# Causal attention with wider score units and keys padded one split sooner; relative attention with the second head's frequencies first and ten fewer unread products

## The edit

In the causal attention, from the second group on, the two lowest query tiles take all four heads in one unit (6 units a group, not 8), with products over several heads' keys side by side; the third kind of the transposed units takes two heads in one bank (10 units a group, not 12). The first group's interleaved projections and unread products are placed at other units, and GpSimd does four, not five, splits before the last group's keys are padded. In the relative attention `frequencies(1)` goes ahead of `diagonal(0)`, and 20 unread products become 7; three are added in the causal attention.

```diff
-        NST = 3 * HG
-        PIECES = 5
+        NST = 5 * HG // 2
+        PIECES = (5, 4)
...
-        NS = 2 * NB
+        FIRST_UNITS = tuple((i, pair) for pair in (0, 2) for i in range(NB))
+        units_of = lambda g: FIRST_UNITS if g == 0 else ((0, 0), (1, 0), (2, 0), (2, 2), (3, 0), (3, 2))
+        heads_of = lambda g, i: HG if g > 0 and i < 2 else 2
+        units_before = lambda g: sum(len(units_of(n)) for n in range(g))
...
-        exp_bank = lambda n: ps[:, 4 + n % 2, :] if n < LAST else ps[:, (4, 5, 0, 3)[(n - LAST) % 4], :]
+        exp_bank = lambda n: ps[:, 4 + n % 2, :] if n < LAST else ps[:, (0, 3, 4, 5)[(n - LAST) % 4], :]
...
-            pair, n = divmod(u, 6)
-            return 2 * pair + n % 2, n // 2
+            pair, n = divmod(u, 5)
+            return (2 * pair + n % 2, n // 2) if n < 4 else (2 * pair, 2)
...
+        def keys_of(g, h, count, lo, hi):
+            slab = keys[g // 2].rearrange("p (s t) -> p s t", t=T)
+            at = (g % 2) * HG + h
+            return slab[:, at:at + count, lo:hi] if count > 1 else slab[:, at, lo:hi]
...  scores
-                w = max(i + 1, 2) * P
-                tile = slice(i * P, (i + 1) * P)
-                for n, bank in enumerate(score_banks(s)):
-                    h = 2 * pair + n
+                tile, banks = slice(i * P, (i + 1) * P), score_banks(s)[:1 if g > 0 and i == 0 else 2]
+                w = max(i + 1, 2) * P if g == 0 else (i + 1) * P
+                per_bank = heads_of(g, i) // len(banks)
+                for n, bank in enumerate(banks):
+                    h, out = first + n * per_bank, ps[:, bank, 0:per_bank * w]
...
-                        pe.matmul(ps[:, bank, 0:w], qst[g % 2][:, tile], keys[g * HG + h][:, 0:w], start=True, stop=False, skip_group_check=True)
-                for bank in score_banks(s):
-                    mm = pe.matmul(ps[:, bank, tile], k["ident_bf"], k["causal_bf"], start=False, stop=True, skip_group_check=True)
+                        pe.matmul(out, qst[g % 2][:, tile], keys_of(g, h, per_bank, 0, w), start=True, stop=False, skip_group_check=True)
+                for bank in banks:
+                    diagonal = ps[:, bank, 0:per_bank * w].rearrange("p (h c) -> p h c", c=w)[:, :, tile]
+                    mm = pe.matmul(diagonal, k["ident_bf"], k["causal_bf"].unsqueeze(1).broadcast_to([P, per_bank, P]), start=False, stop=True, skip_group_check=True)
...  key_scores
-                if g < NG - 1 or u < 2:
+                if g < NG - 1:
                     wait_past(pe, exp_ready, g * NST + u - 1)
-                elif u >= 4:
-                    pe.wait_ge(exp_ready, LAST + u - 3)
+                elif u >= 2:
+                    pe.wait_ge(exp_ready, LAST + max(u - 3, 0))
...
+                pieces = [(h, j, c) for j, c in PARTS[kind]] if kind < 2 else [(h + m, 2, m * 2 * P) for m in range(2)]
...  first group
-                for s in range(NS):
+                for s in range(len(FIRST_UNITS)):
                     scores(0, s)
-                    if s in (1, 4):
-                        project_queries(2 + s // 4)
-                    elif s in (2, 5):
-                        project_keys(2 + s // 4)
-                    elif s != 3:
+                    if s in (2, 6):
+                        project_queries(2 + s // 6)
+                    elif s in (3, 7):
+                        project_keys(2 + s // 6)
+                    else:
                         if s > 3:
-                            pe.wait_ge(kept, 3)
+                            pe.wait_ge(kept, 1)
                         keep_clock(pe, k, ps[:, 7, :], 3)
...  the next group's scores among this group's units
-                    if ahead and u in (2, 4, 5, 6, 7, 8):
-                        scores(p + 1, (2, 4, 5, 6, 7, 8).index(u) + 2)
+                    if ahead and u in (2, 4, 6, 7):
+                        scores(p + 1, (2, 4, 6, 7).index(u) + 2)
...  GpSimd
-                for _ in range(2 * PIECES):
+                for _ in range(2 * PIECES[g - 2]):
                     next(tasks, None)
-                pool.wait_ge(raw_split, PIECES * (g - 1))
+                pool.wait_ge(raw_split, sum(PIECES[:g - 1]))
...  relative attention
-            keep_clock(pe, k, S(2), 6)
+            keep_clock(pe, k, S(2), 4)
+            frequencies(1)
             diagonal(0)
             pe.wait_ge(q_stacked, 1)
-            keep_clock(pe, k, S(0), 6)
-            frequencies(1)
-            keep_clock(pe, k, S(0), 8)
+            keep_clock(pe, k, S(0), 3)
```

More of the change, by code:

```diff
@@ L500, in scores @@
             def scores(g, s):
-                pair, i = divmod(s, NB)
+                i, first = units_of(g)[s]
                 if s == 0:
@@ L507, in scores @@
                         pe.wait_ge(k_padded, HG * (g + 1))
-                wait_past(pe, max_ready, g * NS + s - 1)
-                w = max(i + 1, 2) * P
-                tile = slice(i * P, (i + 1) * P)
-                for n, bank in enumerate(score_banks(s)):
-                    h = 2 * pair + n
+                wait_past(pe, max_ready, units_before(g) + s - 1)
+                tile, banks = slice(i * P, (i + 1) * P), score_banks(s)[:1 if g > 0 and i == 0 else 2]
[3 more added lines that the diff above has]
+                    h, out = first + n * per_bank, ps[:, bank, 0:per_bank * w]
                     if g == 0:
                         r = slice(h * QW, (h + 1) * QW)
-                        pe.matmul(ps[:, bank, 0:w], qst[0][r, tile], kst[0][r, 0:w], start=True, stop=False, skip_group_check=True)
+                        pe.matmul(out, qst[0][r, tile], kst[0][r, 0:w], start=True, stop=False, skip_group_check=True)
                     else:
-                        pe.matmul(ps[:, bank, 0:w], qst[g % 2][:, tile], keys[g * HG + h][:, 0:w], start=True, stop=False, skip_group_check=True)
-                for bank in score_banks(s):
-                    mm = pe.matmul(ps[:, bank, tile], k["ident_bf"], k["causal_bf"], start=False, stop=True, skip_group_check=True)
+                        pe.matmul(out, qst[g % 2][:, tile], keys_of(g, h, per_bank, 0, w), start=True, stop=False, skip_group_check=True)
+                for bank in banks:
+                    diagonal = ps[:, bank, 0:per_bank * w].rearrange("p (h c) -> p h c", c=w)[:, :, tile]
+                    mm = pe.matmul(diagonal, k["ident_bf"], k["causal_bf"].unsqueeze(1).broadcast_to([P, per_bank, P]), start=False, stop=True, skip_group_check=True)
                 mm.then_inc(scores_ready, 1)
             def turn_maxima(g):
-                pe.wait_ge(max_ready, NS * (g + 1))
+                pe.wait_ge(max_ready, units_before(g + 1))
                 if g == 0:
@@ L537, in key_scores @@
                     pe.wait_ge(k_stacked, 2)
-                if g < NG - 1 or u < 2:
+                if g < NG - 1:
                     wait_past(pe, exp_ready, g * NST + u - 1)
-                elif u >= 4:
-                    pe.wait_ge(exp_ready, LAST + u - 3)
+                elif u >= 2:
+                    pe.wait_ge(exp_ready, LAST + max(u - 3, 0))
                 h, kind = bank_of(u)
                 bank = exp_bank(g * NST + u)
-                for j, c in PARTS[kind]:
-                    pe.matmul(bank[:, c:c + T - j * P], keys[g * HG + h][:, j * P:(j + 1) * P], qmax[:, j * P:T], start=(c == 0), stop=False, skip_group_check=True)
-                for _, c in PARTS[kind]:
+                pieces = [(h, j, c) for j, c in PARTS[kind]] if kind < 2 else [(h + m, 2, m * 2 * P) for m in range(2)]
+                for head, j, c in pieces:
+                    pe.matmul(bank[:, c:c + T - j * P], keys_of(g, head, 1, j * P, (j + 1) * P), qmax[:, j * P:T], start=(c == 0), stop=False, skip_group_check=True)
+                for _, _, c in pieces:
                     mm = pe.matmul(bank[:, c:c + P], k["ident_bf"], k["future_bf"], start=False, stop=True, skip_group_check=True)
@@ L553, in values @@
                     wait_past(pe, o_normed, 2 * g)
-                pe.wait_ge(exp_ready, NST * g + HALF + 2 * (kind_of[j] + 1))
+                pe.wait_ge(exp_ready, NST * g + HALF + (2, 4, 5)[kind_of[j]])
                 for h in range(HG):
@@ L606, in last_scores @@
                         values(g - 1, 2)
+                    elif u == 4:
+                        spread_gates()
                     elif u == 5:
-                        spread_gates()
-                    elif u == 6:
                         sums(g - 1)
-                    elif u == 10:
+                    elif u == 8:
                         values(g, 0)
@@ L669, in exp @@
                 wait_past(act, pv_ready, (g * HG + h - NPT) // HG + 1)
-                w = WIDTHS[kind]
-                act.activation(pT[:, (g * HG + h) % NPT, kind * T:kind * T + w], exp_bank(n)[:, 0:w], ACT.Exp, scale=SCALE).then_inc(exp_ready, 1)
+                slot = (g * HG + h) % NPT
+                if kind < 2:
```

(27 more changed lines are left out.)

## What the kernel has to compute

```python
# layer 0, causal attention
dot = jnp.einsum('bqhd,bkhd->bhqk', q, k)
dot = jnp.where(causal[None, None], dot, -jnp.inf)
attn = jax.nn.softmax(dot, axis=-1)
out = jnp.einsum('bhqk,bkhd->bqhd', attn, v).reshape(b, t, h * d)
return out @ Wo
...
# layer 1, relative attention
content = jnp.einsum('bihd,bjhd->bhij', q + u_bias, k)
pos = _relative_shift(jnp.einsum('bihd,jhd->bhij', q + v_bias, p))
attn = jax.nn.softmax((content + pos) * scale, axis=-1)
head = jnp.einsum('bhij,bjhd->bihd', attn, v).reshape(B, S, Dm)
return head @ Wo + bo
```

## Where the time went without the edit

| | us |
|---|---|
| time, median of 3 (lowest to highest) | 267.79 (267.74 to 267.89) |
| profiled execution, its own time | 268.48 |
| its span (slowest core, core 2) | 266.7 |
| spans of the other cores | 264.3 to 265.7 |
| TensorE busy | 250.0 (94%) |
| VectorE busy | 180.9 (68%) |
| ScalarE busy | 146.7 (55%) |
| GpSimd busy | 132.9 (50%) |

### One profiled run, no edit

The page is one execution under the profiler, slowest core; times in us unless marked ns, Lnnn a source line. Parts: engine busy times, 40 slices in busy tenths (PEclk is TensorE's granted clock), DMA queues, the critical chain, the costliest instruction groups (busy, mean ns, idle before and its releaser), DMA issues. The chain is left out here.

```text
span 266.7 us, 4869 instructions; the slowest of 8 cores (264.3 to 266.7 us)
## 1 busy us (share of the span) xinstructions
PE 250.0 (94%) x1683; PEld 188.6 (71%) x1683; DVE 180.9 (68%) x424; ACT 146.7 (55%) x275; POOL 132.9 (50%) x193
## 2 busy tenths in 40 slices
PE   8998879798999999999889999999999998899995
PEld 6545656566566678778556777789989884599994
DVE  2467885737716799999796686778858572582563
ACT  4533736345574655365525757746656566578900
POOL 9538998988701299930171387368857400100000
PEclk9999999799999999999999999999999999999999
DMA  5850323122000553000015300000000000000000
GB/s 111 270 122 0 98 68 123 71 81 79 12 0 0 151 196 130 20 4 0 0 40 180 158 0 1 2 0 2 0 5 0 2 0 2 0 0 2 1 0 20
DMA packets 6455, 13.02 MB, mean 49 GB/s; under 512 B 1696, under 2 KB 4000, under 8 KB 6304
## 3 DMA queue, kind: packets, MB, share of 16 engines
q1 hardware_dynamic: 6432, 12.72, 15.7%
HBM read 12.59 MB, written 0.13 MB: 48 GB/s over the span
## 5 line engine op out<-in xcount | busy, mean ns | idle before, releaser
L671 ACT ACTIVATE cau_pT<-ps 128x512 f32<-128x512 f32 (+1 forms) x48 | 24.1, 529 | 26.3 <-PE ps L547 26.3
L1250 DVE CUSTOM_DVE_ANT_0 ps<-ps,rel_diag 128x512 f32<-128x512 f32 x32 | 22.3, 700 | 15.4 <-PE ps L973 14.0
L736 DVE TENSOR_REDUCE cau_negmax<-ps 128x2 f32<-128x256 f32 (+3 forms) x32 | 25.6, 821 | 8.6 <-PE ps L519 8.4
L1154 ACT ACTIVATE rel_probs<-ps,rel_negmax 128x512 f32<-128x512 f32 x32 | 21.9, 689 | 11.7 <-DVE rel_negmax L1250 11.1
L1159 ACT COPY rel_pT<-ps 128x512 f32<-128x512 f32 x31 | 18.1, 583 | 11.8 <-PE ps L1054 11.8
L67 PE MATMUL ps<-idle 128*128 128x256 bf16 x146 | 21.9, 291 | 2.6 <-DVE ln_modulated L368 1.2
L1951 POOL TENSOR_TENSOR up_lo<-raw,up_hi 128x512 fp32r<-128x512 f32 (+1 forms) x18 | 23.6, 1310 | 1.4
L1545 PE MATMUL ps<-h_hi,up_hi 128*128 128x512 f32 (+1 forms) x68 | 24.1, 354 | 0.0
L1546 PE MATMUL ps<-h_lo,up_hi 128*128 128x512 f32 (+1 forms) x68 | 23.1, 340 | 0.0
L1547 PE MATMUL ps<-h_hi,up_lo 128*128 128x512 f32 (+1 forms) x68 | 23.1, 340 | 0.0
L67 PEld LDWEIGHTS ps<-idle 128*128 128x128 bf16 x146 | 14.9, 107 | 7.4 <-issue 2.0
(11 more groups left out here) (323 smaller groups left out, 677.3 us busy)
## 6 DMA issues: line engine op xcount, KB each, us to landing
raw<-in_up SPq DMA_DIRECT2D x8, 512.0 KB, 3.9
down<-in_down SPq DMA_DIRECT2D x1, 2176.0 KB, 10.5
raw<-in_down SPq DMA_DIRECT2D x2, 512.0 KB, 3.4
const_own<-in_own SPq DMA_DIRECT2D x1, 522.0 KB, 9.4
raw<-in_pe SPq DMA_DIRECT2D x1, 512.0 KB, 3.1
raw<-in_wp SPq DMA_DIRECT2D x1, 512.0 KB, 3.4
wqk<-in_wqk SPq DMA_DIRECT2D x1, 512.0 KB, 7.8
wqk<-in_wqk SPq DMA_DIRECT2D x1, 384.0 KB, 4.9
```

The lines of the kernel that those rows point to most:

```text
L671: act.activation(pT[:, (g * HG + h) % NPT, kind * T:kind * T + w], exp_bank(n)[:, 0:w], ACT.Exp, scale=SCALE).then_inc(exp_ready, 1)
L736: ve.tensor_reduce(negmax[:, i, col:col + QW + 1:QW], ps[:, first:first + 2, 0:(i + 1) * P], AX_X, ALU.max, negate=True).then_inc(max_read ...
L1154: act.activation(probs[:, n % 2, i, :], S(i), ACT.Exp, bias=negmax[:, n, i:i + 1], scale=-1.0).then_inc(exp_ready, 1)
L1250: ve.tensor_tensor_reduce(S(i), S(i), diag_of(n, i), -1.0, -NEG, ALU.add, ALU.min, negmax[:, n, i:i + 1]).then_inc(max_ready, 1)
```

## Measured

Run time went down by 2.2%.

The changed kernel takes 262.06 us (median of 4, 261.96 to 262.11) against 267.84 us (267.74 to 268.29) before: ratio 0.978, 95% interval 0.9764 to 0.9797, 5.8 us less. The profiled execution took 262.01 us at a span of 260.2 us. In a few executions of the kernel before and of some variants the cores of one die ran at a lower clock throughout (282 to 298 us); the ratios leave them out.

The account below looks back on a forecast made before the run. TensorE, working in order, was held back by hand-offs from VectorE's maxima and ScalarE's exponentials. Causal attention 3.7 us less plus head 1.1 us less gave 4.8 us, hence 263.0 us, between 260.6 and 266.0.

Parts of the forecast that it names:

- the exponentials: Causal attention, ScalarE: two exponentials of 390 ns become one of 600 ns, 0.18 us less, eight times: 1.4 us gained.
- Nothing behind either stretch waits for weights or for a fixed time: After the causal attention and the relative attention's head: no such waits, so the 4.8 us gain should stay.
- About 1.0 us back in each of two periods: Causal attention: with 6 score units, not 8, two maxima follow the stacking, not four; 2.0 us gained in all.
- 0.8 us for joined maxima: Causal attention, VectorE: two maxima become one six times, each saving somewhat under 0.18 us by estimate; 0.8 us gained.
- 0.5 us against, for the later projections and the wide last exponential: Causal attention: projections' second half later among the first group's scores, last exponential 600 instead of 390 ns; 0.5 us lost.
- The head, 1.1 us: Relative attention's start: fewer unread products before the first scores, VectorE's first pass 1.3 us sooner, 1.1 us less in the end.
- The rival, a falling clock and 269.5 us: Falls to 1.2 GHz on every core or for longer, and first exponentials waiting behind wide early units: 269.5 us; slower 0.08.

## Review

### Why the prediction was right in its total, and what it left out

The kernel went from 267.84 to 262.06 us; 263.0 us had been forecast. The causal attention takes its 16 heads in four groups, and while one group is worked off the next one's scores are made. The main cause is a pair that only works together: score units of four heads, which shorten the second and third groups' preparation, and the padding of the last group's keys (GpSimd's copies into the tiles that TensorE reads) one split sooner, without which TensorE runs into GpSimd. With the wide score units alone the kernel took 268.91 us (before: 267.88), with the sooner padding alone 267.42 us, and with both and all the rest 262.06 us; taking the sooner padding out of the changed kernel costs 5.1 us (267.18 us). The pair by itself was not run. The nearest is the changed kernel with the exponentials narrow again, 262.57 us, which still has the changed head and the changed order in the first group.

The forecast of 4.8 us came near 5.8 in part by luck: a term far too large (the exponentials) and a gain that nobody priced (the meeting of VectorE and GpSimd, below) stand against each other.

- *Nothing behind either stretch waits for weights or for a fixed time.* This held: between the attentions (62.4 us) and behind the head (116.2 to 116.3 us) nothing moved. What the prediction left out waits inside the causal attention. It priced the engines TensorE, VectorE and ScalarE and left out GpSimd, whose padding (2.6 to 3.0 us) opens the last group's scores. In the kernel before, four of eight cores already waited 0.4 to 1.2 us for it, and the profile labels such a wait only "issue". Core 4 of the kernel before:

```profile
50.18 2.61 POOL L802 CAST up_lo<-cau_kst 32x512 fp32r<-32x512 f32 x4
...
52.89 0.47 PE L517 MATMUL ps<-up_lo,cau_qst 128*128 128x256 f32 x2 [1.16 <-issue]
```

  With the wide score units alone in the kernel before, this wait grew to 1.6 to 2.6 us in all eight cores. The sooner padding ends 0.9 us before it is wanted.
- *About 1.0 us back in each of two periods, since two maxima stand behind the stacking of queries (VectorE's joining of their rounded part and the rest) and not four, and 0.8 us for joined maxima.* The size, 2.8 us, is close; the account is right in part. In a core with full clock the first three groups went from 14.01, 13.18 and 12.92 us to 12.70, 12.25 and 11.78 us, 3.4 us together (3.0 us with the exponentials still narrow: 12.69, 12.30 and 12.13 us). The joined maxima took what was said: 0.42 us twice became 0.69 and 0.69 us twice became 1.22, about 0.15 us saved six times. But the third group, which has no stacking, gained 0.8 us of the 3.0, and in the first most of the gain is another thing: in six of eight cores the stacking in the first group took 1.84 us, not 0.74, because it met GpSimd's subtraction; TensorE then waited 1.1 us for a maximum, and those cores needed 14.0 us for the group where the other two needed 12.9. Against those two the changed kernel's 12.70 us is a gain of 0.2 us only. In the changed kernel the stacking of queries takes 0.74 us there in all cores, but the meeting has moved and not gone: the stacking of keys before it takes 1.78 us in every core, not 1.10, beside another subtraction. The 1.82 us that the prediction read off one core was such a meeting and no property of the operation. Core 0 of the changed kernel, VectorE and then GpSimd:

```profile
30.06 1.78 DVE L740 SCALAR_TENSOR_TENSOR cau_kst<-cau_khi,const,wqk 128x512 fp32r<-128x512 f32 x1
```

```profile
30.01 1.27 POOL L1968 TENSOR_TENSOR up_lo<-raw,up_hi 128x512 fp32r<-128x512 f32 x1
```

- *Eight joined exponentials, 1.4 us.* Oversized more than any other term. With the exponentials narrow again and all else as changed the kernel took 262.57 us, 0.5 us more, but the causal attention as a whole only about 0.1 us more; the rest of the 0.5 us lies in two cores between the attentions, where nothing was changed. The third group gains 0.35 us by them, and the last one loses 0.32 us. ScalarE's 0.18 us each is saved, but ScalarE waits for TensorE before most of them, so only what shortens TensorE's or VectorE's turn counts.
- *0.5 us against, for the later projections and the wide last exponential.* The first part had the wrong sign: the stretch up to the first group fell from 11.89 to 11.61 us, and it is 11.6 us in every variant with the later projections and 11.9 us in both variants without them. The second part is the 0.32 us of the last group.
- *The head, 1.1 us.* Right in mechanism, 0.2 us too small. The stretch from the first projection to VectorE's first pass fell from 9.35 to 8.03 us in every core, and with the head alone put back the kernel took 263.59 us, 1.5 us more, 1.3 us of it in this stretch.
- *The slowest core.* Not priced at all. In the profiled executions a full-clock core gained 4.5 us and the slowest 6.5 us. In the kernel before, which core pays for a meeting on VectorE, a late padding or a short fall of the clock changes from core to core, and 2.4 us lie between the fastest and the slowest; in the changed one 0.8 us.
- *The rival, a falling clock and 269.5 us.* It did not come in the changed kernel, whose mean clock is 1.000 in every core. It is real, though, and where a profile shows it come in the causal attention, TensorE had waited just before: in the changed kernel with the padding one split later seven of eight cores had a mean clock of 0.987 to 0.994, and with the wide scores alone the time came to 268.91 us, near the rival's 269.5. Whether fewer products alone could bring it, no run shows.

What stays open: how much of the 5.8 us is the meeting of VectorE and GpSimd in the first group. The wide units move both the moment and the length of that work; no run moved one alone. The nearest measure is the kernel before with only the sooner padding: there the cores with the meeting took 0.9 to 1.0 us more for the first three groups than those without it. That the narrow score units cost 5.7 us in the changed kernel (267.79 us) overstates them, since that kernel also placed them more densely, and 1 to 3 us of it came only in executions in which the clock of some core fell; at full clock it took 265.9 to 266.5 us.

### What to carry to other kernels

When a stretch becomes shorter, list what each later step waits for on every engine and how long before need it is ready; a background engine that was ready "just in time" turns into the limit, and a wait that the profile calls "issue" is to be matched against the ends of work on the quiet engines. Read the same stretch in all cores before pricing an operation: a duration with two values, or a stretch that differs from core to core, can be a collision, and the slowest core pays for its own in full. See then whether the change removes the collision or only moves it to another instruction. A small move of work on an idle-looking engine can be what makes a larger change pay, so test such parts singly and in pairs.

### What the runs showed of the hardware

VectorE and GpSimd hold each other up, and which of the two pays goes with tens of nanoseconds between their starts. In the kernel before, the stacking on VectorE and the subtraction on GpSimd start together in the first group. Core 0, VectorE and then GpSimd:

```profile
32.61 1.84 DVE L717 SCALAR_TENSOR_TENSOR cau_qst<-cau_qhi,const,wqk 128x512 fp32r<-128x512 f32 x1
```

```profile
32.62 1.28 POOL L1951 TENSOR_TENSOR up_lo<-raw,up_hi 128x512 fp32r<-128x512 f32 x1
```

Core 3, the same two instructions:

```profile
32.62 0.74 DVE L717 SCALAR_TENSOR_TENSOR cau_qst<-cau_qhi,const,wqk 128x512 fp32r<-128x512 f32 x1
```

```profile
32.67 1.84 POOL L1951 TENSOR_TENSOR up_lo<-raw,up_hi 128x512 fp32r<-128x512 f32 x1
```

In core 0 VectorE takes 1.84 us and GpSimd its usual 1.28; in core 3 VectorE takes its 0.74 and GpSimd 1.84. Core 0's group is 14.01 us long and core 3's 12.91. The other cores fit: in the six where VectorE's recorded start lies 0.01 to 0.03 us ahead of GpSimd's it takes 1.83 to 1.85 us, in the two where it lies 0.05 us ahead it takes 0.73 or 0.74 and GpSimd 1.82 or 1.84. The Trainium skill, page "SBUF — State Buffer", section "Who interferes with whom", says that the two engines share one pair of SBUF ports under an exclusive lock. It says there, too, that a VectorE instruction with two SBUF inputs contends with a GpSimd instruction that reads SBUF. The four rows agree that one of the two pays; the loser's loss, 1.10 or 0.56 us, is less than the whole of the other instruction (1.28 or 0.74 us).

TensorE's clock fell to 1.2 GHz behind waits of TensorE, but not behind each, and the length of the wait does not sort them. In the changed kernel with the padding one split later core 0 waited 1.63 us and kept a mean clock of 0.999 (third group 13.65 us), while core 2 waited 1.78 us and had 0.994 (15.44 us). With the wide score units alone in the kernel before it was the other way round: a core that waited 1.62 us was at 1.2 GHz from 52 to 55 us, and one that waited 1.76 us kept its full clock. In the kernel before, the slowest core's clock fell behind a wait of 1.08 us for a maximum, and six cores waited 1.1 us in the first group and kept it. A fall cost as much again as the wait or more: 3.5 to 5.2 us over the third group where the wait alone cost 1.9. The products ran at half speed for 3 to 6 us.
